# A GRU subtraction on GpSimd instead of VectorE, with the planned order of a four-layer graph kernel set anew

## The edit

The subtraction h - n of the GRU (`h_less_n`) goes from VectorE to GpSimd, and the planner is told that it takes 1.6 us there. The leads of the graphs, of the weights' products, and VectorE's price have new values, so the planner gives another order on all engines, another choice of engine for the steps that have one, and other identity products. Two waits for setup steps are added, since under the new order tiles that share memory with raw weights could otherwise be written before those are read.

```diff
--- before.py
+++ after.py
@@ -214,15 +214,15 @@
             "elu": {"ACT": 0.54}, "x": {"DVE": 1.4},
             "gather": {"PE": 0.95}, "sum_hi": {"ACT": 0.5, "DVE": 0.6}, "sum_lo": {"DVE": 0.61},
             "gate": {"PE": 1.4}, "gate_out": {"ACT": 0.64}, "r_n": {"DVE": 0.65}, "n_sum": {"DVE": 0.61}, "n": {"ACT": 0.68},
-            "h_less_n": {"DVE": 0.61}, "z_part": {"DVE": 0.7}, "state": {"DVE": 0.66}, "state_hi": {"ACT": 0.65, "DVE": 0.45},
+            "h_less_n": {"POOL": 1.6}, "z_part": {"DVE": 0.7}, "state": {"DVE": 0.66}, "state_hi": {"ACT": 0.65, "DVE": 0.45},
             "state_lo": {"DVE": 0.61, "POOL": 1.6}, "back": {"PE": 0.35}, "nat_hi": {"ACT": 0.5, "DVE": 0.6}, "nat_lo": {"DVE": 0.6},
             "x_gru": {"DVE": 0.6}, "setup": {"PE": 0.4}, "setup_out": {"DVE": 0.5}}
         LANDING = {"load_x": 4.0, "load_adj": 5.0, "store": 3.0}
         LATENCY = {"PE": 0.25, "ACT": 0.15, "DVE": 0.15, "POOL": 0.15, "SP": 0.1}
         WARM_GAP, WARM_SHARE, WARM_COST = 1.5, 0.7, 0.08
-        HEAD_START = (1057, 263, 391, 115, 172, 157, 85, 75)
-        SETUP_LEAD = 1304.0
-        DVE_PRICE = 0.36
+        HEAD_START = (542, 138, 216, 174, 69, 83, -203, -191)
+        SETUP_LEAD = 667.0
+        DVE_PRICE = 0.22
 
         needs, holds = {}, {}
 
@@ -274,7 +274,7 @@
             if L == "att0":
                 for h in range(H):
                     step("q", k, h, after=[("hT_split", k, L, h), ("setup_out", "g0")], takes=("bank", (k, "q", h), 1), until=[("q_lo", k, h)])
-                    step("q_hi", k, h, after=[("q", k, h), ("setup_out", "v0"), ("setup_out", "v23")])
+                    step("q_hi", k, h, after=[("q", k, h), ("setup_out", "v0"), ("setup_out", "v23"), ("setup_out", "W3")])
                     step("q_lo", k, h, after=[("q_hi", k, h)])
                     step("own", k, h, after=[("vals", k, L, g) for g, r in enumerate(GROUPS) if h in {t // TH for t in r}], takes=("bank", (k, "own", h), 1), until=[("own_out", k, h)])
                     step("own_out", k, h, after=[("own", k, h), ("hT_split", k, L, h)])
@@ -326,7 +326,7 @@
                              until=[("gate_out", k, l, h, g) if g < 3 else ("n_sum", k, l, h)])
                         if g < 3:
                             step("gate_out", k, l, h, g, after=[("gate", k, l, h, g)] + [("gather", k, l, i, PARTS - 1) for i in range(H)]
-                                 + [("setup_out", "wg_in", i) for i in range(GRU_LAYERS)])
+                                 + [("setup_out", "wg_in", i) for i in range(GRU_LAYERS)] + [("setup_out", "w_hh", i) for i in range(3)])
                     step("r_n", k, l, h, after=[("gate_out", k, l, h, 0), ("gate_out", k, l, h, 2)])
                     step("n_sum", k, l, h, after=[("r_n", k, l, h), ("gate", k, l, h, 3)])
                     step("n", k, l, h, after=[("n_sum", k, l, h)])
@@ -769,6 +769,7 @@
                 if k < 2:
                     act.wait_ge(*made("setup_out", "v0"))
                     act.wait_ge(*made("setup_out", "v23"))
+                    act.wait_ge(*made("setup_out", "W3"))
                 act.activation(half_of(part_hi[k], h), bank_of(k, "q", h), ACT.Identity, bias=v0_s2[:]).then_inc(*signal("q_hi", k, h))
 
             def vals_out(k, L, g):
@@ -817,6 +818,8 @@
                     act.wait_ge(*made("setup_out", "bias"))
                     for i in range(GRU_LAYERS):
                         act.wait_ge(*made("setup_out", "wg_in", i))
+                    for i in range(3):
+                        act.wait_ge(*made("setup_out", "w_hh", i))
                 if g < 2:
                     for i in range(H):
                         act.wait_ge(*made("gather", k, l, i, PARTS - 1))
@@ -1042,10 +1045,6 @@
                 hn = half_of(gru_hn[k], h)
                 dve.tensor_tensor(hn, bank_of(k, "gate", l, h, 3), hn, ALU.add).then_inc(*signal("n_sum", k, l, h))
 
-            def h_less_n(k, l, h):
-                dve.wait_ge(*made("n", k, l, h))
-                dve.tensor_tensor(half_of(gru_r[k], h), half_of(extra[k], h), half_of(gru_hn[k], h), ALU.subtract).then_inc(*signal("h_less_n", k, l, h))
-
             def z_part(k, l, h):
                 dve.wait_ge(*made("gate_out", k, l, h, 1))
                 dve.wait_ge(*made("h_less_n", k, l, h))
@@ -1080,7 +1079,7 @@
             do = {"setup_out": setup_out, "mask": do_mask, "edges": do_edges, "stats": do_stats, "mean_var": do_mean_var, "shift": do_shift, "h_nat": h_nat_pair, "hT": hT,
                   "hT_split": hT_split, "nat_split": nat_split, "q_lo": q_lo, "vals_out": vals_out, "s1": s1, "own_out": own_out, "best": best,
                   "less": do_less, "keep": keep, "mixed": mixed, "x": do_x, "sum_hi": do_sum_hi, "sum_lo": do_sum_lo, "r_n": r_n, "n_sum": n_sum,
-                  "h_less_n": h_less_n, "z_part": z_part, "state": state, "state_hi": state_hi, "state_lo": state_lo, "nat_hi": nat_hi,
+                  "z_part": z_part, "state": state, "state_hi": state_hi, "state_lo": state_lo, "nat_hi": nat_hi,
                   "nat_lo": nat_lo, "x_gru": x_gru}
             for what, *at in order["DVE"]:
                 do[what](*at)
@@ -1113,12 +1112,16 @@
                 pool.wait_ge(adj_loaded[k][t // CHUNK], 16 * (k // 2 + 1))
                 pool.tensor_scalar(edges[k][:, t, :], adj_in[k][:, t, :], 0, 0, ALU.is_equal, ALU.is_equal).then_inc(*signal("edges", k, t))
 
+            def h_less_n(k, l, h):
+                pool.wait_ge(*made("n", k, l, h))
+                pool.tensor_tensor(half_of(gru_r[k], h), half_of(extra[k], h), half_of(gru_hn[k], h), ALU.subtract).then_inc(*signal("h_less_n", k, l, h))
+
             def state_lo(k, l, h):
                 pool.wait_ge(*made("state_hi", k, l, h))
                 pool.wait_ge(*made("state", k, l, h))
                 pool.tensor_tensor(half_of(hT_lo[k], h), half_of(extra[k], h), half_of(hT_hi[k], h).bitcast(F32), ALU.subtract).then_inc(*signal("state_lo", k, l, h))
 
-            do = {"rstd": do_rstd, "mask": do_mask, "edges": do_edges, "state_lo": state_lo}
+            do = {"h_less_n": h_less_n, "rstd": do_rstd, "mask": do_mask, "edges": do_edges, "state_lo": state_lo}
             for what, *at in order["POOL"]:
                 do[what](*at)
 
```

## The program it belongs to

```python
def _gru_cell(inp, h, w_ih, w_hh, b_ih, b_hh):
    gi = inp @ w_ih.T + b_ih
    gh = h @ w_hh.T + b_hh
    i_r, i_z, i_n = jnp.split(gi, 3, axis=-1)
    h_r, h_z, h_n = jnp.split(gh, 3, axis=-1)
    r = jax.nn.sigmoid(i_r + h_r)
    z = jax.nn.sigmoid(i_z + h_z)
    n = jnp.tanh(i_n + r * h_n)
    return (1.0 - z) * n + z * h
...
A = (adj != 0).astype(x.dtype)
h = x
for i in range(L):
    m = jnp.einsum('bnd,de->bne', h, weight[i])
    aggr = jnp.einsum('bst,bsd->btd', A, m)
    h = _gru_cell(aggr, h, w_ih, w_hh, b_ih, b_hh)
```

## Where the time went without the edit

| of the profiled execution | before |
|---|---|
| its own time / span | 1195.69 us / 1193.9 us |
| TensorE (PE) busy | 1136.0 us, 95% |
| VectorE (DVE) busy | 926.7 us, 78% |
| ScalarE (ACT) busy | 829.2 us, 69% |
| GpSimd (POOL) busy | 494.1 us, 41% |
| identity products of `keep_clock` (L741) | 204, 28.9 us busy |
| masks and edges on GpSimd (L1109, L1114) | 108, 399.1 us busy, 3.7 us each |
| mean granted clock of TensorE | 0.995 |

### One profiled run, no edit

The page is one execution under the profiler, slowest core; times in us unless marked ns, Lnnn a source line. Parts: engine busy times, 40 slices in busy tenths (PEclk is TensorE's granted clock), DMA queues, the critical chain, the costliest instruction groups (busy, mean ns, idle before and its releaser), DMA issues.

```text
span 1193.9 us, 22874 instructions
## 1 busy us (share of the span) xinstructions
PE 1136.0 (95%) x8000; PEld 1018.5 (85%) x8000; DVE 926.7 (78%) x2248; ACT 829.2 (69%) x1312; POOL 494.1 (41%) x252
## 2 busy tenths in 40 slices
PE   7999999999999999989999999999999999999997
PEld 6787898889878988978898888789988998878987
DVE  5976697877668989866687776779998676668886
ACT  1766586676457987856676675567997874457897
POOL 5840014980010499991105960011599990001000
PEclk9999999999999999999999999999999999999999
DMA  9100300100312001000300101230011000000001
GB/s 304 52 1 1 142 1 1 36 1 2 141 49 94 2 19 54 1 2 1 142 1 1 37 1 40 103 139 4 1 37 36 1 2 1 1 1 1 1 2 36
DMA packets 30222, 44.53 MB, mean 37 GB/s; under 512 B 3360, under 2 KB 21920, under 8 KB 30112
## 3 DMA queue, kind: packets, MB, share of 16 engines
q1 hardware_dynamic: 27696, 42.48, 10.0%
q10 hardware_dynamic: 2416, 0.59, 0.2%
HBM read 38.87 MB, written 4.19 MB: 36 GB/s over the span
## 4 chain that ended last, share of the span: by engine, by line
PE 66%; DVE 10%; ACT 6%; issue 5%; POOL 4%; DVEq 0%; ACTq 0%; POOLq 0%
PE psum L678 21%; PE psum L695 13%; PE psum L551 9%; PE psum L556 7%; PE psum L558 6%; PE psum L557 6%; PE psum L628 3%; DVE scores L982 3%; POOL mask L1109 2%; ACT scores L790 2%; POOL edges L1114 2%; ACT scores L797 1%; ACT turned L803 1%; DVE stats L907 1%; DVE turned L996 1%
## 5 line engine op out<-in xcount | busy, mean ns | idle before, releaser
L678 PE MATMUL psum<-vals,turned 128*128 128x129 f32 x3072 | 422.7, 283 | 17.0 <-DVE turned L996 7.5
L678 PEld LDWEIGHTS psum<-vals,turned 128*128 128x128 f32 x3072 | 372.5, 192 | 24.6 <-DVE turned L996 9.2
L982 DVE CUSTOM_DVE_ANT_0 scores<-psum,mask 128x1024 f32<-128x1024 f32 x192 | 233.5, 1217 | 33.5 <-PE psum L551 19.9
L1101 POOL TENSOR_SCALAR rstd<-mean_var 128x4 f32<-128x4 f32 x64 | 14.1, 221 | 515.3 <-DVE mean_var L913 495.5
L797 ACT ACTIVATE scores<-scores,shift_by 128x1024 f32<-128x1024 f32 x192 | 218.8, 1144 | 6.2 <-DVE shift_by L989 4.9
L1109 POOL TENSOR_SCALAR mask<-adj_in 128x1024 bf16<-128x1024 int32 x55 | 204.2, 3714 | 39.2 <-DVE scores L982 35.1
L1114 POOL TENSOR_SCALAR edges<-adj_in 128x1024 fp32r<-128x1024 int32 x53 | 194.9, 3697 | 2.0 <-DVE mask L894 1.5
L551 PE MATMUL psum<-ident_r,scores_r 128*128 128x128 f32 x1536 | 187.5, 253 | 7.5 <-ACT scores L797 6.1
L803 ACT ACTIVATE turned<-psum 128x512 f32<-128x512 f32 x270 | 155.2, 590 | 48.1 <-PE psum L551 46.6
L551 PEld LDWEIGHTS psum<-ident_r,scores_r 128*128 128x128 f32 x1536 | 155.4, 140 | 17.3 <-ACT scores L797 7.4
L790 ACT ACTIVATE scores<-scores,s_col 128x1025 f32<-128x1025 f32 x128 | 146.6, 1145 | 32.8 <-DVE scores L982 28.6
(11 more groups left out here) (142 smaller groups left out, 1956.0 us busy)
## 6 DMA issues: line engine op xcount, KB each, us to landing
adj_in<-in_adj SPq DMA_DIRECT2D x32, 1024.0 KB, 9.0
xs<-in_x SPq DMA_DIRECT2D x16, 256.0 KB, 3.2
out_x<-h_nat SPq DMA_DIRECT2D x16, 256.0 KB, 2.4
raw_w_hh<-in_L_gnn_w_hh SPq DMA_DIRECT2D x1, 192.0 KB, 7.8
raw_w_ih<-in_L_gnn_w_ih ACTq DMA_DIRECT2D x1, 192.0 KB, 8.0
raw_weight<-in_L_gnn_weight SPq DMA_DIRECT2D x1, 192.0 KB, 7.9
raw_W<-in_L_gnn_W ACTq DMA_DIRECT2D x2, 64.0 KB, 6.0
w_vals<-in_L_gnn_W ACTq DMA_DIRECT2D x2, 64.0 KB, 9.1
```

Source lines behind the costliest of these rows:

```text
L678: m = pe.matmul(acc(k, L, t), tile_of(turned_of(k, L, t), i), vals[k][:, i, 0:VW], start=t % 2 == 0 and i == 0, stop=i == T - 1, skip_grou ...
L982: dve.tensor_tensor_reduce(scores_of(k, L, t), logit.rearrange("p b n -> p (b n)"), mask[k][:, t, :], 1.0, LOWEST, ALU.add, ALU.max, top_o ...
```

## On the chip

Change in run time: +0.83%.

The changed kernel takes 1206.11 us against 1196.55 us (medians), a ratio of 1.0083 with a 95% interval of 1.0059 to 1.0106: slower by 9.6 us. The prediction was 1191 us, with a range of 1181 to 1205.

The account below looks back on a forecast made before the run. The prediction took TensorE to bound the kernel, busy for 1136.0 of 1193.9 us. It took 7 us won less 1 us for the longer chain, 1197.3 - 6 = 1191 us, with a range of 1181 to 1205.

Parts of the forecast that it names:

- Step 1: On VectorE, 48 subtractions (32.9 us) leave; a little over half of TensorE's 12.4 us of waits goes, winning 7 us.
- Step 2: In the GRU, each state comes some 0.6 us later via GpSimd; the other graph's work covers it, costing about 1 us.
- Step 3: In the planner's choice of engine, VectorE's lower price may bring masks back and eat part of the gain; no size given.
- The stated way to slower: On GpSimd, subtractions queue behind masks; TensorE gaps of some 0.25 us for each of 48, 12 us, giving 1209; slower 0.25.

## Review

### Why the prediction was wrong

**The main cause.** The kernel became 9.6 us slower (1206.1 against 1196.6 us) because the new order leaves no room for the time that the subtraction takes ahead of each new GRU state; the old order covered it on VectorE, where cutting it to an eighth changed nothing (1197.7 us). The medians of the runs, in us:

| order and identity products | VectorE, 512 columns | VectorE, 64 | GpSimd, 512 | GpSimd, 64 |
|---|---|---|---|---|
| those of before | 1196.6 | 1197.7 | 1213.2 | not run |
| those of the change | 1205.7 | not run | 1206.1 | 1194.5 |

With the subtraction cut to 64 of its 512 columns, and every order, crossing and identity product of the changed kernel kept, 11.6 of its microseconds went and it stood level with the kernel before (ratio 0.9988, 0.9970 to 1.0006). TensorE was then idle for 58.4 us, against 65.0 us in the changed kernel and 57.9 us before. So the new order isn't slow without the subtraction's time. GpSimd isn't the cause by itself either: with the whole subtraction put back on VectorE the new order took 1205.7 us, which can't be told apart from the changed kernel. The move alone, in the old order, cost 16.5 us; the new order gave back 7.1 us of that.

**Step 1: VectorE's relief is worth 7 us. This failed.** The prediction took a little over half of TensorE's two largest waits on VectorE, 12.4 us together, to go with VectorE's load. With 22.5 us taken off VectorE in the old order and nothing put on GpSimd the kernel took 1197.7 us, a ratio of 1.0008 (0.9995 to 1.0021): the relief alone is worth nothing. TensorE's waits on VectorE there are much as they were, 7.2 in place of 7.5 us on the turned scores and 4.6 in place of 4.9 us on the split of the turned input. In the changed kernel 2.9 of the 12.4 us went (to 4.7 and 4.8 us), while the waits on the new state and on the normalized input grew by 6.0 and 5.4 us. VectorE was busy for 78% of the span, and what held TensorE up was when single steps came, not how many there were.

**Step 2: the longer chain costs about 1 us, as the other graph's work covers it. This failed too, and it is the larger miss.** The duration was right: 1.294 us on GpSimd for 0.686 us on VectorE. The cover was not: that no row named the subtraction as what TensorE waited for was read as slack for a slower one. The price was 16.5 us in the old order, and in the new one 11.6 us between the whole subtraction and an eighth of it. That the changed kernel lies only 0.4 us above the new order with the subtraction on VectorE doesn't save the step, as VectorE's shorter one isn't covered there either. TensorE's wait on the new state went from 0.9 to 6.9 us, and to 11.1 us with the move alone; with 64 columns in the new order it was 4.6 us and with the subtraction on VectorE 7.5 us, so that a good part of it came with the order.

The traces show three things behind the price; how it divides among them isn't shown. First, the duration itself. Second, GpSimd's list: in the old order VectorE waited 15.7 us in 10 places for a subtraction. Two of the 48 stood behind a mask where TensorE then waited 3.50 and 4.53 us for the state, and the stretches around these two hold 9.0 and 3.8 us of the 18.3 us by which the span grew. So most of the move's price there arose around two places where a mask stood ahead in GpSimd's list. The new order brought VectorE's wait down to 1.0 us in one place. Third, VectorE is slowed while GpSimd works: `z_part`, the step right behind the subtraction, with both inputs in SBUF (the engines' working memory), went from a mean of 683 to 921 ns. That is 12.0 us in all, over a third of the 33.3 us that VectorE gave away; 8.1 us of it went again with the subtraction cut to 64 columns.

The Trainium skill says in "SBUF — State Buffer", section "Who interferes with whom", that a VectorE instruction with two SBUF inputs contends with a GpSimd instruction that reads SBUF. The trace agrees: of the 48 `z_part` of the changed kernel the 25 that overlap GpSimd's work by over 0.1 us take 1.14 us on the mean and the other 23 take 0.68 us, while `n_sum`, an earlier step of the GRU with one input in PSUM (the memory that TensorE writes to), takes 0.69 us in either case. Of the 25, the 18 that overlap a subtraction on GpSimd take 1.30 us and the 7 that overlap only its other work 0.72 us.

**Step 3: the lower price on VectorE may bring masks back. Right in kind, wrong in what came.** Masks and edges on VectorE went from 20 to 19. What came were 19 more copies of turned (transposed) scores, 13.1 us, and 9 more of turned inputs, 6.1 us. With the slowed steps VectorE ended at 932.9 us, above the 926.7 us of before.

**The stated way to slower** was subtractions that queue behind masks and TensorE gaps of 0.25 us for each of the 48, giving 1209 us. It named the side, and that it came near the time is in part luck. Its queueing is what the move alone showed, at few places and not at each of the 48. Under the new order there was hardly any queueing, and TensorE's wait on the state was 6.9 us in 9 places.

**A cost that the prediction didn't have** is TensorE's clock. In the changed kernel the gather matmuls took 309.6 us in place of 303.8 us for the same work, with a mean granted clock of 0.991 in place of 0.995. After three waits near the end of the last GRU, 2.47 us together, they ran at the lower of the two levels. But with the subtraction cut to 64 columns they still took 308.0 us, so that most of the 5.8 us came with the new order and not with the subtraction's time. In all the span grew by 7.1 us of idle time and 1.9 us of busy time, although 3.7 us of identity products had gone.

**What stays open.** How the 11.6 us divide between the later state and the slowed VectorE steps isn't shown: the cut to 64 columns takes both away, and it makes the subtraction shorter (0.325 us) than VectorE's was (0.686 us). Why the new order has no room for the subtraction on VectorE either (1205.7 us) is shown at one place only. Near the end of the last GRU a subtraction stood there between a state and its cast, and 3.6 of the 12.4 us between the profiled executions of that run and the one with 64 columns arose around it. That order had planned VectorE without the subtraction, and VectorE was then busy for 944.0 us; that its steps come late for this reason elsewhere is argued only. The new order with VectorE's subtraction cut to 64 columns wasn't run. The old and new leads planned for the other engine gave 1250.4 and 1225.4 us, so they too can't be judged apart from the engine that they were set for.

### What to carry to other kernels

A busy engine off the critical path isn't worth relieving until a run with the work simply cut out shows a gain; here that run showed none. A step that no wait names can still have no slack: before it goes to a slower engine, look at what follows it in the chain, at what stands ahead of it in the new engine's list, and at which neighbours are slowed while it runs. When a change moves a step and sets orders anew, run the old order with the step moved, the new order with the step moved back, and the new order with the step's time cut out; planning each anew with the other's settings tells little.

### What the runs showed of the hardware that was not expected

- A GpSimd subtraction of 128x512 slows VectorE steps that read both inputs or a cast's input from SBUF: near the end of the last GRU a cast of 0.43 us took 1.40 us, and the step that makes the state took 1.66 us in place of 0.69 us. VectorE's copies of turned scores out of PSUM kept their 0.68 us (mean 682 ns before, 685 ns after). GpSimd is slowed as well: two subtractions in a row took 3.43 us there, where the median of one is 1.29 us.
- The cost of GpSimd's subtraction over VectorE's was 1.294 against 0.686 us, a ratio of 1.89; the Trainium skill ("GPSIMD Engine Reference", section 3.1, "Elementwise — side-by-side cycle accounting") gives 1.96 for an addition of 2048 columns, which is close.
- Short waits can cost TensorE more than themselves: with the move alone, a wait of 3.50 us stood in a stretch of 15 us with a mean granted clock of 0.74 (1.00 before), and TensorE fell back by 9.0 us around it.
